# A depthwise 5x5 convolution on 8x16 patches in two float32 contractions, with its rim gathered, instead of three Hankel blocks in split precision

### What is the reference?

```python
x = a + o * Wp[0]                                  # block 1: softmax attention within each row of 64 pixels
qkv = einsum('oc,bchw->bohw', w_qkv, x)            # 384 channels, 64x64, 8 images
dw = conv_general_dilated(qkv, w_dw, padding=[(2, 2), (2, 2)], feature_group_count=384)   # depthwise 5x5
agg = einsum('goi,bgihw->bgohw', w_pw, dw.reshape(B, 48, 8, H, W))    # 8x8 in each of 48 groups
ms = concatenate([qkv, agg], axis=1)
q, k, v = relu(ms.q), relu(ms.k), ms.v             # 32 heads of 8
kv = einsum('bhnd,bhne->bhde', k, [v, 1])
att = (q @ kv)[..., :-1] / ((q @ kv)[..., -1:] + 1e-15)
out = x + batchnorm(einsum('oc,bchw->bohw', w_proj, att))
```

### What does the change do?

A tile is now a patch of 8 rows and 16 columns. Its 5x5 convolution needs the 128 pixels of the patch and a rim of two pixels around it: 32 pixels above, 32 below, 24 at the left with its corners and 24 at the right. So one channel takes two float32 matmuls of 256 columns: the taps on the patch itself (own) and the taps on the rim (rim, 112 of 128 partitions in use). The two tap matrices of a group come ready from the host, 1 MB a group, in one transfer. Nothing is split any more in the convolution. For each pair ScalarE copies own, VectorE copies the upper and lower rim from the same loaded group by two copies on 32 partitions each, and GpSimd copies the left and right rim by two additions of zero on 32 partitions each. The side pixels stand in a tensor of their own in device memory (side_pixels), gathered from raw_qkv by ten transfers for each image during the first stage; for the last image this is done at the head of the second stage, where the first groups take their sides straight from raw_qkv. The order of pixels changes between the stages, so the first stage's x1_hi and x1_lo and the third stage's q are written or read in runs of 16. The aggregated q is stored in one transfer a head instead of 16. The order of elements in dw is (channel, tile) instead of (tile, channel).

```diff
+def side_copies(sp, raw_dram, side_dram, b, which, stored):
+    at = b * (BATCH_TILES * D)
+    for i, (col, _) in enumerate(SIDES):
+        if i in which:
+            src = raw_dram[:, :, bass.ds(at, BATCH_TILES * D)].rearrange("g (r c) e -> g r c e", c=PATCH_COLS)[:, :, col:col + 2, :]
+            dst = side_dram[:, i, 0:2 * PATCH_ROWS, bass.ds(at, BATCH_TILES * D)].rearrange("g (r c) e -> g r c e", c=2)
+            sp.dma_start(dst, src).then_inc(stored, 16)
+    length = (BATCH_TILES - STEP_TILES) * D
+    for i, (col, _) in enumerate(SIDES):
+        for below in range(2):
+            for c in range(2):
+                if 2 + 4 * i + 2 * below + c not in which:
+                    continue
+                first = 0 if below else PATCH_ROWS - 2
+                to = at + (0 if below else STEP_TILES * D)
+                take = at + (STEP_TILES * D if below else 0)
+                src = raw_dram[:, :, bass.ds(take, length)].rearrange("g (r c) e -> g r c e", c=PATCH_COLS)[:, first:first + 2, col + c, :]
+                rows = 2 * PATCH_ROWS + 4 * below + 2 * c
+                sp.dma_start(side_dram[:, i, rows:rows + 2, bass.ds(to, length)], src).then_inc(stored, 16)
...
+                copies = {4: (0, 1), 5: (2, 3, 4), 6: (5, 6, 7), 7: (8, 9)}.get(j, ())
+                if copies and past(ib, 1) and within(ib, B):
+                    if j == 4:
+                        sp.wait_ge(raw_stored, 16 * 2 * ib)
+                        if past(ib, 2):
+                            sp.wait_ge(keep["side_stored"], 16 * SIDE_COPIES * (ib - 1))
+                    side_copies(sp, raw_dram, side_dram, ib - 1, copies, keep["side_stored"])
...
-                    act.copy(x1_hi[:, jb % 2, :], x1[:, jb, :]).then_inc(x1_hi_done, 1)
+                    act.copy(tiled(x1_hi[:, jb % 2, :]), by_patch(x1[:, jb, :])).then_inc(x1_hi_done, 1)
...
-        PAD = BATCH_TILES + 2
-        hankel_hi = [sb(f"hankel_hi{k}", [P, 2, 3 * P], F32R) for k in range(PAIRS)]
-        hankel_lo = [sb(f"hankel_lo{k}", [P, 2, 3 * P], F32R) for k in range(PAIRS)]
-        raw_hi = [sb(f"raw_hi{k}", [P, 2, B, PAD], F32R) for k in range(PAIRS)]
-        raw_lo = [sb(f"raw_lo{k}", [P, 2, B, PAD], F32R) for k in range(PAIRS)]
-        pw = [sb(f"pw_diag{s}", [P, SET_TILES, D]) for s in range(2)]
-        pw_hi, pw_lo = sb("pw_diag_hi", [P, SET_TILES, D], F32R), sb("pw_diag_lo", [P, SET_TILES, D], F32R)
-        dw = [sb("dw0", [P, TILES, D]), staged[KINDS].rearrange("p (t d) -> p t d", d=D)]
+        taps, halo = keep["taps"], keep["halo"]
+        zero = sb("zero", [P, 1])
+        own = [sb(f"own{k}", [P, 2, TILES]) for k in range(PAIRS)]
+        rim = [sb(f"rim{k}", [P, 2, TILES]) for k in range(PAIRS)]
+        pw = [sb(f"pw_diag{s}", [P, D, SET_TILES]) for s in range(2)]
+        pw_hi, pw_lo = sb("pw_diag_hi", [P, D, SET_TILES], F32R), sb("pw_diag_lo", [P, D, SET_TILES], F32R)
+        dw = [sb("dw0", [P, SETS, P]), staged[KINDS].rearrange("p (i e) -> p i e", e=P)]
...
+            def load_sides(h, s):
+                flat = halo[s][:].rearrange("p t d -> p (t d)")
+                for i, (_, shift) in enumerate(SIDES):
+                    to, end, first = max(0, -shift * D), TILES * D + min(0, -shift * D), (2 + i) * QUADRANT
+                    sp.dma_start(flat[first:first + SIDE_ROWS, to:end],
+                                 side_dram[bass.ds(s * HEADS + h, 1), i, :, to + shift * D:end + shift * D]
+                                 .rearrange("g p e -> (g p) e")).then_inc(halo_loaded[s], 16)
...
                     if past(n, 1):
-                        sp.wait_ge(taps_lo_done, PAIRS * n)
-                    load_taps(sp, args, keep, hl, sl)
-                    if past(n, 1):
-                        sp.wait_ge(raw_lo_done, PAIRS * n)
+                        sp.wait_ge(own_done, PAIRS * n)
+                        sp.wait_ge(rim_done, PAIRS * n)
                     else:
                         sp.wait_ge(keep["head_stored"][sl], 16)
                     if not past(h, 1) and s == 1:
                         sp.wait_ge(raw_stored, ALL_STORED)
                     load_raw(hl, sl)
+                    if past(n, 1):
+                        sp.wait_ge(side_done, PAIRS * n)
+                    if not past(n, 1):
+                        sp.wait_ge(keep["side_stored"], 16 * SIDE_COPIES * B)
+                    load_sides(hl, sl)
+                    if past(n, 1):
+                        sp.wait_ge(dw_mm, PAIRS * n)
+                    load_taps(sp, args, keep, hl, sl)
                 if s == 2:
                     sp.wait_ge(pw_out, HEAD_CHUNKS * h + CHUNKS)
-                    for i in range(SETS):
-                        sp.dma_start(qa_dram[i * SET_TILES:(i + 1) * SET_TILES, bass.ds(h * D, D), :], q_agg[:, i, :]).then_inc(q_stored, 16)
+                    sp.dma_start(qa_dram[:, bass.ds(h * D, D), :].rearrange("i d (t x) -> (d t) i x", x=P), q_agg).then_inc(q_stored, 16)
...
+            sp.wait_ge(raw_stored, ALL_STORED)
+            sp.wait_ge(keep["head_stored"][2], 16)
+            sp.wait_ge(keep["side_stored"], 16 * SIDE_COPIES * (B - 1))
+            side_copies(sp, raw_dram, side_dram, B - 1, range(SIDE_COPIES), keep["side_stored"])
...
+            def take_sides(h, s, k):
+                pair = HEAD_PAIRS * h + PAIRS * s + k
+                if k == 0:
+                    if past(h, 1):
+                        pool.wait_ge(halo_loaded[s], 16 * (FIRST_PARTS + 2 * h) if s < 2 else 16 * 2 * (h + 1))
+                    else:
+                        pool.wait_ge(halo_loaded[s], 16 * (FIRST_PARTS if s < 2 else 2))
+                if past(pair, PAIRS):
+                    pool.wait_ge(dw_mm, pair - PAIRS + 1)
+                src = halo[s][:].rearrange("p (r t) d -> p d r t", t=STEP_TILES)
+                dst = rim[k][:].rearrange("p c (r t) -> p c r t", t=STEP_TILES)
+                for quadrant, t, done in ((2, 1, left_done), (3, 0, side_done)):
+                    part, tiles = slice(quadrant * QUADRANT, (quadrant + 1) * QUADRANT), slice(t, t + STEP_TILES - 1)
+                    shape = [QUADRANT, 2, TILES // STEP_TILES, STEP_TILES - 1]
+                    pool.tensor_tensor(dst[part, :, :, tiles], src[part, 2 * k:2 * k + 2, :, tiles],
+                                       zero[part, 0].unsqueeze(1).unsqueeze(1).unsqueeze(1).to_broadcast(shape), ALU.add).then_inc(done, 1)
+                    pool.wait_ge(done, pair + 1)
             def group(h, s):
-                pool.wait_ge(taps_loaded[s], 16 * (P // QUADRANT) * (h + 1))
-                corners = bass.AP(hankel[s], 0, [list(hankel[s][:].ap[0]), [W, D * BLOCKS], [W - 2, 2], [1, 2]])
-                mask = spread(keep["consts"][:, CORNER:CORNER + 4].rearrange("p (a b) -> p a b", b=2), 1, D * BLOCKS)
-                pool.tensor_tensor(corners, corners, mask, ALU.mult).then_inc(corners_done, 1)
...
             def convolve(h, s, k):
                 pair = HEAD_PAIRS * h + PAIRS * s + k
-                pe.wait_ge(taps_lo_done, pair + 1)
-                pe.wait_ge(raw_lo_done, pair + 1)
+                if k == 0:
+                    pe.wait_ge(taps_loaded[s], 16 * (h + 1))
+                pe.wait_ge(own_done, pair + 1)
+                pe.wait_ge(rim_done, pair + 1)
+                pe.wait_ge(side_done, pair + 1)
                 if past(pair, 2):
                     pe.wait_ge(dw_out, pair - 1)
                 for c in range(2):
-                    out = ps_dw[k % 2][:, c, :].rearrange("p (b t) -> p b t", b=B)
-                    for m in range(3):
-                        at = slice(m * P, (m + 1) * P)
-                        tiles = slice(m, m + BATCH_TILES)
-                        pe.matmul(out, hankel_hi[k][:, c, at], raw_hi[k][:, c, :, tiles], start=m == 0, stop=False)
-                        pe.matmul(out, hankel_hi[k][:, c, at], raw_lo[k][:, c, :, tiles], start=False, stop=False)
-                        mm = pe.matmul(out, hankel_lo[k][:, c, at], raw_hi[k][:, c, :, tiles], start=False, stop=m == 2)
+                    pe.matmul(ps_dw[k % 2][:, c, :], taps[s][:, 0, 2 * k + c, :], own[k][:, c, :], start=True, stop=False)
+                    mm = pe.matmul(ps_dw[k % 2][:, c, :], taps[s][:, 1, 2 * k + c, :], rim[k][:, c, :], start=False, stop=True)
                 mm.then_inc(dw_mm, 1)
...
-            def taps_upper(h, s, k):
+            def take_own(h, s, k):
                 pair = HEAD_PAIRS * h + PAIRS * s + k
                 if k == 0:
-                    act.wait_ge(corners_done, KINDS * h + s + 1)
+                    act.wait_ge(raw_loaded[s], 16 * (h + 1))
                 if past(pair, PAIRS):
                     act.wait_ge(dw_mm, pair - PAIRS + 1)
-                act.copy(hankel_hi[k][:], hankel[s][:, 2 * k:2 * k + 2, :]).then_inc(taps_hi_done, 1)
-            def raw_upper(h, s, k):
-                if k == 0:
-                    act.wait_ge(raw_loaded[s], 16 * (h + 1))
```

(126 more changed lines are left out.)

112 lines of the change are left out of this document (63 added, 49 removed).

### What did one profiled run look like?

The page is one execution under the profiler, slowest core; times in us unless marked ns, Lnnn a source line. Parts: engine busy times, 40 slices in busy tenths (PEclk is TensorE's granted clock), DMA queues, the critical chain, the costliest instruction groups (busy, mean ns, idle before and its releaser), DMA issues. The chain is left out here.

```text
span 1447.9 us, 34645 instructions
## 1 busy us (share of the span) xinstructions
PE 1365.3 (94%) x11553; PEld 1195.9 (83%) x11553; DVE 1234.2 (85%) x2285; ACT 867.5 (60%) x1547; POOL 344.4 (24%) x319
## 2 busy tenths in 40 slices
PE   4999999999996899999999999999999989999999
PEld 3999999999996899988899988899988975555554
DVE  4878878878885899999999999999999956777777
ACT  3666666666664667766666866667766734333332
POOL 3333333333332011111011111011111004333331
PEclk9999999999998899999999999999999989999999
DMA  5465756756756976667866677866677344666663
GB/s 136 147 188 180 219 181 187 219 174 194 219 166 187 255 188 157 159 176 197 206 169 159 158 182 196 210 158 157 160 188 197 91 145 132 204 205 207 207 203 124
DMA packets 265766, 260.00 MB, mean 180 GB/s; under 512 B 13441, under 2 KB 226689, under 8 KB 259585
## 3 DMA queue, kind: packets, MB, share of 16 engines
q1 hardware_dynamic: 265728, 259.53, 65.4%
HBM read 158.82 MB, written 100.66 MB: 179 GB/s over the span
## 5 line engine op out<-in xcount | busy, mean ns | idle before, releaser
L715 PE MATMUL ps_dw<-raw_hi,hankel_hi 128*128 128x256 f32 x1152 | 348.2, 302 | 24.5 <-DVE raw_lo L880 9.6
L717 PE MATMUL ps_dw<-raw_hi,hankel_lo 128*128 128x256 f32 x1152 | 332.1, 288 | 0.0
L716 PE MATMUL ps_dw<-raw_lo,hankel_hi 128*128 128x256 f32 x1152 | 331.7, 288 | 0.0
L715 PEld LDWEIGHTS ps_dw<-raw_hi,hankel_hi 128*128 128x128 f32 x1152 | 220.8, 192 | 34.1 <-issue 34.1
L880 DVE TENSOR_TENSOR raw_lo<-raw_stage,raw_hi 128x256 fp32r<-128x256 f32 x384 | 233.6, 655 | 15.3 <-ACT raw_hi L818 9.6
L818 ACT CAST raw_hi<-raw_stage 128x512 fp32r<-128x512 f32 x192 | 228.5, 1191 | 11.7 <-DMA raw_stage<-raw_qkv 11.7
L716 PEld LDWEIGHTS ps_dw<-raw_lo,hankel_hi 128*128 128x128 f32 x1152 | 220.9, 192 | 0.0
L717 PEld LDWEIGHTS ps_dw<-raw_hi,hankel_lo 128*128 128x128 f32 x1152 | 220.3, 191 | 0.0
L876 DVE TENSOR_TENSOR hankel_lo<-hankel,hankel_hi 128x768 fp32r<-128x768 f32 x192 | 185.7, 967 | 8.2 <-ACT hankel_hi L813 8.0
L813 ACT CAST hankel_hi<-hankel 128x768 fp32r<-128x768 f32 x192 | 161.2, 840 | 4.6 <-DVE dw_v L950 3.6
L409 DVE COPY raw_stage<-ps_qkv 128x384 f32 (+1 forms) x128 | 71.3, 557 | 65.4 <-PE ps_qkv L330 63.9
(11 more groups left out here) (152 smaller groups left out, 3083.7 us busy)
## 6 DMA issues: line engine op xcount, KB each, us to landing
raw_stage<-raw_qkv SPq DMA_DIRECT2D x48, 1024.0 KB, 8.7
raw_qkv<-raw_stage SPq DMA_DIRECT2D x15, 3072.0 KB, 12.5
hankel<-in_taps SPq DMA_DIRECT2D x96, 292.0 KB, 5.7
hankel<-in_taps SPq DMA_DIRECT2D x96, 290.0 KB, 6.5
x_in<-in_x SPq DMA_DIRECT2D x64, 256.0 KB, 3.5
x_steps<-x SPq DMA_DIRECT2D x64, 256.0 KB, 2.2
q_aggregated<-raw_stage SPq DMA_DIRECT2D x256, 64.0 KB, 2.0
raw_stage<-q_aggregated SPq DMA_DIRECT2D x64, 256.0 KB, 3.5
```

What stands on the lines that cost most here:

```text
L715: pe.matmul(out, hankel_hi[k][:, c, at], raw_hi[k][:, c, :, tiles], start=m == 0, stop=False)
L716: pe.matmul(out, hankel_hi[k][:, c, at], raw_lo[k][:, c, :, tiles], start=False, stop=False)
L717: mm = pe.matmul(out, hankel_lo[k][:, c, at], raw_hi[k][:, c, :, tiles], start=False, stop=m == 2)
```

### How fast was the old version?

| | before |
|---|---|
| median of 3 runs | 1444.5 us (1443.07 to 1445.3) |
| the profiled execution, its own time | 1449.69 us |
| its span in the profile | 1447.9 us |
| TensorE (PE) busy | 1365.3 us, 94% |
| weight loads (PEld) busy | 1195.9 us, 83% |
| VectorE (DVE) busy | 1234.2 us, 85% |
| ScalarE (ACT) busy | 867.5 us, 60% |
| GpSimd (POOL) busy | 344.4 us, 24% |
| device memory traffic | 260.00 MB, mean 180 GB/s |

### What was predicted before the run?

GpSimd was taken to set the second stage's pace at 40.5 us a head, saving 16 times 3.5, 56 us; with 11 us of costs, 1444.5 - 56 + 11 = about 1400 us, between 1335 and 1500.

### What happened to the run time?

New time over old: 0.9419, so faster.

| | before | after |
|---|---|---|
| median, four runs of each | 1444.9 us (1443.07 to 1446.3) | 1360.59 us (1359.83 to 1362.37) |
| span in the profile | 1447.9 us | 1360.6 us |
| TensorE busy | 1365.3 us, 94% | 1266.3 us, 93% |
| VectorE busy | 1234.2 us, 85% | 1127.2 us, 83% |
| ScalarE busy | 867.5 us, 60% | 717.0 us, 53% |

The ratio is 0.9419, with a 95% interval of 0.9403 to 0.9435: 84 us faster.

The account below looks back on a forecast made before the run.

Parts of the forecast that it names:

- TensorE is freed of 5 us a head: Second stage, convolution: 216 records of 26.8 us a head become 96 records of 21.8 us, which frees 5 us a head.
- VectorE falls to about 34 us: Second stage: VectorE, busy about 42 us a head, falls to about 34, under TensorE's 37.
- the term for the subtractions that go away: Second stage, VectorE: 24 subtractions of 655 ns and 12 of 967 ns disappear, 27.3 us a head.
- The rim copies were put at 1.0 us: Second stage, VectorE: 24 strided copies of 448 elements at 2.3 ns an element, about 1.0 us each, add 24 us.
- 6 us a head where 5 were guessed: Second stage, VectorE: its evictions, now in runs of 16, were guessed to save about 5 us.
- GpSimd now probably sets the pace, 40.5 us a head: Second stage: GpSimd, idle before, has 30 to 45 us a head and probably sets the pace; 40.5 us taken.
- the guessed span of 1.0 to 1.8: Second stage, GpSimd: 24 strided additions of 384 elements a head, expected at 1.0 to 1.8 us each.
- The costs: First stage's copies between places in device memory, about 6 us; gathering the last image at the boundary, about 5 us.
- The forecast of "slower", 1520 us,: Second stage: GpSimd additions of 1.8 us make 47 to 48 us a head, 1520 us in all; slower had chance 0.26.

### Why was the prediction right in its direction and range, and 40 us too high?

The prediction was 1400 us in a range of 1335 to 1500, and faster at 0.71; measured were 1360.6 us against 1444.9 us, a gain of 84 us where 44.5 were forecast.

**The main cause.** The change took about 6 us a head from each of the two engines that were almost full in the second stage. TensorE's convolution went from 216 records at 0.124 us (26.8 us a head) to 96 at 0.215 us (20.6 us); VectorE's busy time went from 42.8 to 36.1 us. A head went from 43.84 to 37.47 us, and the second stage from 710.9 to 615.8 us. That both were needed is shown on the kernel before: with a third of the convolution's matmuls left out (8.9 us a head of TensorE) it gained 30 us and VectorE was busy 99.8%; with 12 subtractions a head cut from 256 to 32 elements (4.9 us a head of VectorE) it gained 40 us and TensorE was busy 99.5%; with both cuts it gained 96 us.

**"TensorE is freed of 5 us a head": right, a little small.** The estimate took half of the streaming part of a 512-column record, 0.227 us; measured were 0.215 us and so 6.2 us a head. Where TensorE was never kept waiting, a head took 41.1 us before (with VectorE lightened) and 34.3 us after (with GpSimd's additions cut to 6 elements), 6.8 us less.

**Float32 alone gives nothing; the patches have to come with it.** With float32 on the old three blocks, unsplit, the kernel took 1457.7 us, 12.5 us more than before, at 44.6 us a head with TensorE always busy, although VectorE was busy only 45%. From there to the 34.3 us of the patches are 10.3 us, the 48 records of 0.215 us of the third block. The patches with the split kept were not run. As an estimate, six fp32r products a channel would be 144 records of 0.124 us, 17.9 us a head against 20.6, but the subtractions would stay on VectorE.

**"VectorE falls to about 34 us": the total near, its terms not.** Measured were 36.1 us. The largest error is the term for the subtractions that go away: 24 of 655 ns and 12 of 967 ns add up to 27.3 us a head, but these records overlap others, and in the kernel before with all of them gone VectorE was busy 22.8 us a head less. The rim copies were put at 1.0 us by 2.3 ns an element for the subtraction; its row gives 2.6 (655 ns over 256 elements), and the copies don't keep that pace. Alone they take 0.56 us; their means of 776 and 1074 ns come from waiting for GpSimd. So 24 us were predicted and 22.2 measured, and that these come so close is luck: 13.5 us of copying and 8.7 us of waiting. The copies out of PSUM shrank from 1.13 us (and twice 0.68 us for v) to 0.69 us, 6 us a head where 5 were guessed.

**"GpSimd now probably sets the pace, 40.5 us a head": this step failed, and it is most of the 40 us.** The sum took 3.5 us off a head; measured were 6.4. The additions took 1.17 us, in the guessed span of 1.0 to 1.8 but near its low end, where 40.5 us with 4 us of mixing matrices ask for 1.52; and GpSimd was busy 30.6 us of 37.5. Alone an addition took 1.03 us, twice the 0.52 us of the corner product with half its elements; the average of that product (0.887 us) did not carry over. Nor did GpSimd's results hold TensorE: in the steady heads the side additions of a pair had ended 5.1 us or more before TensorE started its convolution. All waits of TensorE there are for VectorE's copies out of PSUM (raw_stage and dw, line 1005), and none is for a side addition.

```profile
PE ps_dw L828 <- DVE raw_stage L1005: 22.2, 39, 0.8
PE ps_tr L845 <- DVE raw_stage L1005: 6.0, 13, 0.5
PE ps_tr L845 <- DVE dw L1005: 1.0, 1, 1.0
PE ps_dw L828 <- DVE dw L1005: 0.8, 1, 0.8
```

(Columns: who waited for whom, us in total, times, longest.) Yet GpSimd's additions are not free: with them cut to 6 elements the kernel took 1313.9 us, 47 us less. The prediction had costed the two engines as if neither held the other. The additions' price is paid by VectorE, whose rim copies, within SBUF (the on-chip memory from which the engines read), wait for them: 24 copies a head at 0.925 us on average instead of 0.56 us are 8.7 us of VectorE. The Trainium skill, page "SBUF — State Buffer", section "SBUF: two separate sides", says that GpSimd and a VectorE operation in a two-port mode, such as a float32 copy within SBUF, take one shared pair of ports under an exclusive lock held for the whole instruction, and that the later one is blocked. The trace agrees: with the second rim copy cut to 8 elements (1338.0 us, 23 us less than the kernel after), each of the 97 such copies that started during an addition took 0.92 to 1.05 us and ended after it, by 0.03 us in the median, against 0.16 us without an addition.

**The costs: near.** The first stage, which now holds the copies from device memory to device memory, is 5.2 us longer (6 by guess), and the gap at the boundary grew by 4.1 us, from 9.6 to 13.7 (5 by guess). Not foreseen were 7 us in the first head: TensorE waited 6.9 us at 489.5 us for the sides of the second group, whose transfers stand on the queue behind the last stores of raw_qkv. On the SyncE queue of after:

```profile
471.67 8.02 SPq L127 DMA_DIRECT2D raw_qkv<-raw_stage  x3
479.73 3.33 SPq L677 DMA_DIRECT2D raw_stage<-raw_qkv  x1
483.10 0.70 SPq L697 DMA_DIRECT2D halo<-raw_qkv  x1
483.84 1.65 SPq L705 DMA_DIRECT2D halo<-raw_qkv  x4
485.54 0.71 SPq L697 DMA_DIRECT2D halo<-raw_qkv  x1
486.29 1.78 SPq L705 DMA_DIRECT2D halo<-raw_qkv  x4
```

That the 7 us go away with another order of these transfers was not tried. Nor was the first stage without its copies; that its 5.2 us are theirs is read from the DMA share alone (0.61 to 0.72).

**The forecast of "slower", 1520 us,** needed additions of 1.8 us on average. The longest of all 384 took 1.46 us, so it was never near.

### What carries over to other kernels?

When two engines are both above nine tenths, a change has to be costed on both, and what it leaves on the fuller one bounds the time: here single cuts gave 30 and 40 us and the pair 96. Read an engine's floor from a run in which the other is light; in the busy time up to 1 us a head of waiting was hidden. Don't add up durations of records that overlap: VectorE's subtractions added up to 27.3 us a head, and leaving them out freed 22.8. Work moved to an idle GpSimd is not free if VectorE copies within SBUF at the same time: ask what VectorE will wait for, and not only whether GpSimd has room.

### What did the runs show of the hardware that was not expected?

- A VectorE copy between places in SBUF waited for a GpSimd addition already running: 8 elements took 0.16 us alone and 0.92 to 1.05 us when they started during an addition; the second copy of 448 elements took 0.56 us alone and 1.31 us or more in all 125 cases in which it started during one. GpSimd suffered less: its additions took at best 1.03 us and 1.17 us in the median.
- The 448-element copy took 0.56 us with a source stride of 8 elements, 1.25 ns an element, where the subtraction of 256 elements with the same stride on one of its operands took 0.655 us, 2.6 ns an element.
- Copies out of PSUM that write in runs of 16 elements took 0.69 us for 512 elements, those that wrote every eighth element 1.13 us.
- A float32 matmul of 256 columns costs two records at 0.215 us each, 0.43 us; the fp32r matmul of 256 columns costs one of 0.124 us. So three fp32r products (0.37 us) take less of TensorE than one float32 product (0.43 us), and float32 paid here only with a block fewer and with the splits gone from VectorE.
